# Row copy of the sign weights loaded whole, sums of squares ahead of the last rope rotation, all high halves on ScalarE

## The chip, the cores and the metric

The kernel runs on the eight cores of one Trainium2 chip, one batch element on each core; the weights are copied to every core. A core has TensorE (PE), VectorE (DVE), ScalarE (ACT), GpSimd (POOL) and SyncE (SP, which here only issues transfers). The metric is the device time in microseconds of the slowest of the eight cores.

## The reference

Per batch element: `x` is 224 x 1024, `ctx` is 750 x 1024, `seg` holds one position in the context for each of the 224 rows.

```python
x = x + xattn(layernorm(x), ctx, seg)      # attention to a window of 9 context rows
x = x + ffn(layernorm(x))                  # one matmul with a binarized weight

def xattn(q, kv, seg):
    kv_c, q_c = kv @ W_kvc, q @ W_dq                       # 256 and 384 columns
    q_nope, q_rope = q_c @ W_uq, rope(q_c @ W_qr)          # 16 heads of 128 and 64
    k_nope, v, k_rope = kv_c @ W_uk, kv_c @ W_uv, rope(kv_c @ W_kr)
    scores = (q_nope . k_nope + q_rope . k_rope) / sqrt(192)
    good = (k_id <= seg) & (k_id >= seg - 8)               # else -1e30
    return (softmax(scores) @ v) @ W_o

def ffn(x):                                                # weight: 1024 x 1024 (out, in)
    alpha = mean(abs(weight), axis=1)
    return x @ (where(weight >= 0, 1, -1) * alpha).T + bias
```

## The kernel before

All engines run programs of their own, written out by hand and tied together by counted semaphores. There is no planner: each engine works strictly in the order of its program.

Products that need more than one pass are made from a high half (a rounded copy in the type fp32r) and a low half (the rest), each a matmul operand. So most matrices are split into two halves before TensorE takes them.

The stages, in order of time:

1. *Table* (to about 36 us). For six chunks of 125 context rows, TensorE forms `kv_c` and the rope keys. For each chunk VectorE multiplies the rope part by cosine and sine (`row_rotate`, L754 to L766), GpSimd combines it, and ScalarE stores the row to a table in device memory.
2. *Layernorm and query down-projection*. ScalarE squares the centred x (L447). VectorE adds the squares (`norm_sqsum`, L666 to L672) into TMP. TensorE does the first third of `q_c` (m = 0 of L1063), with the transposes and the rope matmul of the last chunk in between; then, at m = 1, it waits for the sum of squares and for the last rotation, and sums TMP over partitions (L1070). In VectorE's program `row_rotate(NC - 1)` stands ahead of `norm_sqsum(0)` (L785, L786).
3. *Query loop* over eight pairs of heads; GpSimd gathers key tiles from the table meanwhile.
4. *Attention* over 16 tiles of 14 queries. The gathered keys G lie in one SBUF area of 16 tiles of 640 columns; `pv_mm` counts the tiles whose weighted sums TensorE has made, after which a tile is free.
5. *Value projection*, 8 units `uv`, and *output projection*, 32 units `wo` (L1247 to L1274).
6. *Second layernorm and the binarized matmul*, from the last `wo` unit to the end.

Weights come in units of 128 x 512 (256 KB for `uv` and `wo`) through eight slots: SyncE loads unit u when TensorE has used unit u - 8 (`w_used`). For a `wo` unit the high half is a copy and the low half a subtraction. Which engine makes them is listed in HI_BY and LO_BY (L76 to L80): for even `wo` units ScalarE makes the high half (L436) and GpSimd the low half (L357); for odd units VectorE makes both (L639, L642).

The binarized matmul needs the weight twice. The signs come from `ff` (8 loads of 512 KB, one ahead of every third `wo` unit from `wo` 8 on, L337), passed by VectorE through `signs` (L943). The mean magnitudes `alpha` come from a copy by rows, `ffn`, 8 loads of 512 KB into FFR, which lies over freed key tiles: seven slots, the first seven loads are issued after the last `uv` load, each when the tiles below it are free; the eighth reuses slot 0 and is issued ahead of `wo` 10, once the first magnitude is made (L326 to L332). ScalarE makes a magnitude by one Abs with a running sum (`magnitude`, L577 to L580), one after every second `wo` unit from `wo` 7 on (L615 to L617).

VectorE's program in the output projection (L945 to L966) goes by v = 0 to 7: low halves up to unit 9 + 3v, then a sign pass. Ahead of unit 25 it also adds the first half of the output into X (`add_output`, two additions, L933) and forms part of the sum for the mean, XSUM. XSUM lies in the same SBUF area, at columns 7168 to 8064.

```python
FFR_SLOTS = 2 * KD * N * 2 // D          # = 7 ; slot m is columns 1024 m to 1024 (m + 1)
for m in range(KD):                      # ScalarE, KD = 8, NW = 8
    split(at("wo", NW - 1 + 2 * m))      # its high halves up to wo 7, 9, 11, ...
    magnitude(m)
```

Of the kernel before, what the change touches and what calls it, by code (L numbers as in the profile page):

```python
# [19 lines left out]
B, N, D = 8, 224, 1024  # L20
# [9 lines left out]
WIN = LOOKBACK + 1  # L30
# [3 lines left out]
NGRP = N // QG  # L34
NT = NGRP // GPT
TQ = GPT * QG
ROWS_S = H * QG
PAIRS = H // 2
KD, KC, KV = D // 128, QC // 128, KVC // 128
# [5 lines left out]
TW = LO + KVC  # L45
# [10 lines left out]
NW = 8  # L56
# [12 lines left out]
FF_LOADS = 8  # L69
FF_FROM = [INDEX[("wo", NW + 3 * i)] for i in range(FF_LOADS)]  # L70
FFR_FROM = INDEX[("uv", 0)] + NW
FFR_SLOTS = 2 * KD * N * 2 // D


RAW = ("dq", "uq", "qr")
HI_BY, LO_BY = [], []  # L76
for kind_, i_ in UNITS:
    odd = i_ % 2 == 1
    HI_BY.append(None if kind_ in RAW else "pool" if kind_ == "uv" else "dve" if kind_ == "wo" and odd else "act")
    LO_BY.append(None if kind_ in RAW else "dve" if kind_ == "wo" and odd else "pool")  # L80


# [8 lines left out]
def at(kind, i):  # L91
    return INDEX[(kind, i)]
# [24 lines left out]
PW = P_OH + GPT * ROWS_S  # L117
# [27 lines left out]
def program(nc, x, ctx, seg, segg, kvc, kr, dq, uq, uk, qr, uv, wo, ff, ffn, bias, cst, pre, out):  # L145
# [5 lines left out]
    with es:  # L151
# [8 lines left out]
        def sem(name):  # L160
            return es.enter_context(nc.semaphore(name))
# [15 lines left out]
        FF_N = KD * D  # L177
# [18 lines left out]
        PROD = GF[:, 3 * KD * N:4 * KD * N].rearrange("p (k n) -> p k n", k=KD)  # L196
        XSUM = GF[:, o:o + 4 * N].rearrange("p (k n) -> p k n", k=4)
        o += 4 * N
        FFR = GF[:, 0:FFR_SLOTS * D].rearrange("p (b n) -> p b n", b=FFR_SLOTS)
        PRE = GF[:, o:o + PW]  # L200
        PEN = [GF[0:QG, o + PW + NGRP * WIN * i:o + PW + NGRP * WIN * (i + 1)].rearrange("p (g j) -> p g j", j=WIN) for i in range(3)]
        assert G_EARLY * TW <= o
        assert o + PW + 3 * NGRP * WIN <= NT * TW and FFR_SLOTS * D <= 4 * KD * N and PAIRS // 2 * TW <= o


        QC_N, NOPE_N, RSP_N = KC * N, 8 * N, 4 * N
# [51 lines left out]
        g_dma = [sem(f"g_dma{i}") for i in range(NT)]  # L258
        row_dma = [sem(f"row_dma{i}") for i in range(NR)]
        ff_dma = [sem(f"ff_dma{i}") for i in range(FF_LOADS)]  # L260
        ffr_dma = [sem(f"ffr_dma{i}") for i in range(FFR_SLOTS)]
        names = (
            "clear qr_clear qr_lo_pool pt_clear idx_seg idx_mm idx_chain idx_ready mask_ready perm_ready "
            "tab_mm row_full row_hi row_lo row_t_mm row_t rope_mm row_rt row_rope mean_mm mean_hi mean_lo mean_clear "
# [32 lines left out]
        def _(sp):  # L297
# [25 lines left out]
            for c in range(4, NC):  # L323
                ctx_load(c)
            for u in range(len(UNITS)):
                for m in range(KD):  # L326
                    if u == FFR_FROM + (0 if m < FFR_SLOTS else NW + 2):
                        if m < FFR_SLOTS:
                            sp.wait_ge(S["pv_mm"], -(-(m + 1) * D // TW))
                        else:  # L330
                            sp.wait_ge(S["alpha_abs"], m - FFR_SLOTS + 1)
                        sp.dma_start(FFR[:, m % FFR_SLOTS, :], ffn[:, D * m:D * (m + 1)]).then_inc(ffr_dma[m % FFR_SLOTS], 16)  # L332
                if u in FF_FROM:
                    i = FF_FROM.index(u)
                    part = slice(FF_N // FF_LOADS * i, FF_N // FF_LOADS * (i + 1))
                    sp.wait_ge(S["w_used"], at("uv", PAIRS - 1) + 1)
                    sp.dma_start(FFW[:, part], ff[:, part]).then_inc(ff_dma[i], 16)  # L337
                unit(u)
# [87 lines left out]
        def _(act):  # L426
# [149 lines left out]

            def magnitude(m):  # L577

                act.wait_ge(ffr_dma[m % FFR_SLOTS], 16 * (m // FFR_SLOTS + 1))
                act.activation(FFR[:, m % FFR_SLOTS, :], FFR[:, m % FFR_SLOTS, :], ACT.Abs, accum_out=ALPHA[:, m:m + 1]).then_inc(S["alpha_abs"], 1)  # L580

            for t in range(NT - 1):
                keys_high(t + 1)
# [29 lines left out]
                if h % 2 and h >= 5:  # L613
                    split(at("uv", h // 2 - 2) + NW)
            for m in range(KD):  # L615
                split(at("wo", NW - 1 + 2 * m))
                magnitude(m)  # L617
            split(len(UNITS))
            act.activation(preload[:, :], eps[:, :], ACT.Sqrt)
            for i in range(NG):  # L620
# [8 lines left out]
        def _(dve):  # L629
# [138 lines left out]
            for c in range(NC):  # L768
                e = c % 2
                if c:  # L770
                    row_rotate(c - 1)
                dve.wait_ge(S["row_hi"], c + 1)
                dve.tensor_tensor(ROW[0:CK, c % NR, KVC:2 * KVC], PS[0:CK, 6 + e, 0:KVC], ROW[0:CK, c % NR, 0:KVC].bitcast(f32),  # L773
                                  ALU.subtract).then_inc(S["row_lo"], 1)
                if c == 2:
                    segments()
                    x_sums()
                if c == 3:
                    window_mask(0)
                    for i in range(NG):  # L780
                        norm_center(0, i, 2)
                if c == 4:
                    window_mask(1)
                    key_index()
            row_rotate(NC - 1)  # L785
            norm_sqsum(0)  # L786
            norm_rstd(0)

            def query_scale(m):
# [148 lines left out]
            def signs(v):  # L938

                part = slice(D * v, D * (v + 1))  # L940
                if D * v % (FF_N // FF_LOADS) == 0:
                    dve.wait_ge(ff_dma[D * v // (FF_N // FF_LOADS)], 16)
                dve.tensor_scalar(R1[:, part], FFW[:, part], 0.0, 0.5, ALU.is_ge, ALU.subtract).then_inc(S["ff_sign"], 1)  # L943

            for v in range(KD):  # L945
                unit = NW + 3 * v + 1
                if unit > H + 7:
                    split(at("wo", H + 7))
                    if v and unit - 3 <= H + 7:

                        dve.wait_ge(S["w_used"], at("wo", H - 1) + 1)
                        add_output(0, 0, 4, 4)
                        dve.wait_ge(S["x_add"], 1)
                        dve.tensor_tensor(XSUM[:, 0:2, :], X[:, 0:2, :], X[:, 2:4, :], ALU.add).then_inc(S["x_chain"], 1)
                split(at("wo", unit))
                signs(v)
# [410 lines left out]
```

## Time and profile before

| | |
|---|---|
| time, median of 3 runs | 236.05 us (232.83 to 239.36) |
| time of the profiled execution | 238.0 us |
| its span, slowest core (2) | 236.2 us |
| spans of the eight cores | 219.5 to 236.2 us |
| busy, core 2: PE, DVE, ACT, POOL | 202.7, 147.8, 111.2, 85.4 us |

The page shows one execution on the slowest core. An engine's busy share is a mean over stages; where a stage ends, it is the last wait that counts. Times in the rows are microseconds from the start of the span. PE is a matmul, PEld the load of its weights; PEclk is the clock granted to TensorE as a share of 2.4 GHz, so that 0.50 is 1.2 GHz and a mean between 0.50 and 1.00 is a stretch with both. DMA share is the mean busy share of the core's 16 DMA engines. A releaser in brackets is what ended the idle time of the engine ahead of that instruction.

### The profile page before, as it was taken

Reading aid. Unit: us, or ns where it says so; the run is one execution under the profiler, and the core shown is the slowest. Engines: PE = TensorE matmul, PEld = TensorE weight load, DVE = VectorE, ACT = ScalarE, POOL = GpSimd, SP = SyncE. Lnnn points to the kernel's source line nnn. Section 1 sums busy time; section 2 is a strip of 40 time slices with the busy share of each in tenths; the row PEclk is TensorE's granted clock in tenths of the full one; section 3 lists DMA queues with packets and bytes.
Section 4 is the critical chain, followed back from the end, with each engine's and each line's share of the span. In section 5 each row is a group of like instructions: output and inputs, shape, how many; then the busy total and the mean of one; then the engine's idle time right before and its main releaser. Section 6 shows DMA issues by size and latency. Waiting matters only on the chain.

```text
span 236.2 us, 3835 instructions; the slowest of 8 cores (219.5 to 236.2 us)
## 1 busy us (share of the span) xinstructions
PE 202.7 (86%) x1312; PEld 187.2 (79%) x1312; DVE 147.8 (63%) x334; ACT 111.2 (47%) x271; POOL 85.4 (36%) x86
## 2 busy tenths in 40 slices
PE   0699998799899997899999965999969984697993
PEld 0588887699899997799899855999858874696993
DVE  0002784723876949357777896377348899935675
ACT  0222235401775647767888964364237433202460
POOL 9702111205565753599800000044225475100413
PEclk9999999799999999999999998599999999599998
DMA  5999933356898898350253340246999996000004
GB/s 106 293 301 338 338 123 106 113 161 170 265 289 274 288 290 288 106 163 3 92 178 97 99 154 11 86 138 167 311 314 309 333 345 226 0 0 0 3 3 155
DMA packets 20617, 41.55 MB, mean 176 GB/s; under 512 B 2456, under 2 KB 8327, under 8 KB 20598
## 3 DMA queue, kind: packets, MB, share of 16 engines
q1 hardware_dynamic: 16746, 33.23, 44.2%
q0 software_dynamic: 1280, 5.24, 7.6%
q10 hardware_dynamic: 2572, 2.83, 4.1%
q8 instruction: 11, 0.18, 0.3%
q14 instruction: 8, 0.07, 0.1%
HBM read 38.46 MB, written 2.84 MB: 175 GB/s over the span
## 4 chain that ended last, share of the span: by engine, by line
PE 49%; DVE 25%; DMA 14%; issue 5%; ACT 5%; POOL 1%; ACTq 0%; POOLq 0%; DVEq 0%
PE ps L1047 9%; PE ps L1115 8%; DMA w_raw<-in_wo 7%; PE ps L1249 6%; PE ps L1078 4%; DMA w_raw<-in_uk 4%; PE ps L990 4%; PE ps L992 3%; PE ps L991 3%; DMA split_f<-in_ctx 3%; DVE probs_t L889 3%; DVE split L895 3%; PE ps L1250 3%; PE ps L1287 2%; DVE split L943 1%
## 5 line engine op out<-in xcount | busy, mean ns | idle before, releaser
L357 POOL TENSOR_TENSOR w_low<-w_raw,w_high 128x512 fp32r<-128x512 f32 x32 | 43.1, 1349 | 84.5 <-ACT w_high L436 83.9
L1249 PE MATMUL ps<-heads_split,w_high 128*128 128x448 f32 x128 | 44.0, 396 | 8.3 <-DVE w_low L642 7.3
L1249 PEld LDWEIGHTS ps<-heads_split,w_high 128*128 128x128 f32 x128 | 25.1, 196 | 13.0 <-DVE w_low L642 8.1
L1250 PE MATMUL ps<-heads_split,w_low 128*128 128x224 f32 x128 | 34.8, 272 | 0.0
L1047 PE MATMUL ps<-split_f 128*125 128x256 f32 x96 | 25.9, 412 | 7.9 <-DMA split_f<-in_ctx 7.9
L436 ACT ACTIVATE w_high<-w_raw 128x512 fp32r<-128x512 f32 x24 | 15.1, 631 | 31.2 <-DMA w_raw<-in_wo 23.4
L1115 PE MATMUL ps<-parts,w_raw 128*128 128x224 f32 x144 | 28.6, 353 | 0.0
L1047 PEld LDWEIGHTS ps<-split_f 128*125 128x125 f32 x96 | 18.4, 204 | 10.6 <-DMA split_f<-in_ctx 7.9
L1115 PEld LDWEIGHTS ps<-parts,w_raw 128*128 128x128 f32 x144 | 26.6, 190 | 0.1
L1250 PEld LDWEIGHTS ps<-heads_split,w_low 128*128 128x128 f32 x128 | 25.6, 200 | 0.0
L639 DVE CAST w_high<-w_raw 128x512 fp32r<-128x512 f32 x16 | 13.5, 842 | 9.9 <-DMA w_raw<-in_wo 9.9
L382 POOL DMA_INDIRECT gathered_split<-key_table,idx x16 | 15.6, 974 | 3.9 <-issue 2.9
L1287 PE MATMUL ps<-gathered_split,split 128*128 128x224 f32 x128 | 15.1, 276 | 1.2 <-ACT gathered_split L443 1.0
L1287 PEld LDWEIGHTS ps<-gathered_split,split 128*128 128x128 f32 x128 | 14.6, 192 | 1.7 <-issue 1.3
L1176 PE MATMUL ps<-split,parts_split 128*128 128x224 f32 x96 | 14.7, 288 | 0.0
L378 POOL TENSOR_TENSOR gathered<-parts 125x64 f32<-125x64 f32 x12 | 4.8, 416 | 27.4 <-DVE parts L763 27.4
L642 DVE TENSOR_TENSOR w_low<-w_raw,w_high 128x512 fp32r<-128x512 f32 x16 | 14.1, 882 | 0.6
L773 DVE TENSOR_TENSOR gathered_split<-ps,gathered_split 125x256 fp32r<-125x256 f32 x6 | 2.5, 424 | 16.8 <-ACT gathered_split L478 16.8
L889 DVE TENSOR_TENSOR probs_t<-ps,probs_t 64x112 fp32r<-64x112 f32 x32 | 8.7, 271 | 6.4 <-ACT probs_t L570 6.0
L1176 PEld LDWEIGHTS ps<-split,parts_split 128*128 128x128 f32 x96 | 12.0, 192 | 0.2
L1078 PE MATMUL ps<-gathered,w_raw 128*128 128x224 f32 x48 | 11.4, 394 | 0.4 <-DVE parts L763 0.4
L990 PE MATMUL ps<-split,w_high 128*128 128x224 f32 x32 | 10.5, 327 | 1.4 <-DVE split L895 1.4
(163 smaller groups left out, 486.8 us busy)
## 6 DMA issues: line engine op xcount, KB each, us to landing
w_raw<-in_wo SPq DMA_DIRECT2D x32, 256.0 KB, 6.6
gathered<-in_ffn SPq DMA_DIRECT2D x8, 512.0 KB, 3.5
split_f<-in_ff SPq DMA_DIRECT2D x8, 512.0 KB, 7.9
w_raw<-in_uq SPq DMA_DIRECT2D x16, 192.0 KB, 5.1
split_f<-in_ctx SPq DMA_DIRECT2D x5, 500.0 KB, 12.4
w_raw<-in_uk SPq DMA_DIRECT2D x8, 256.0 KB, 4.3
w_raw<-in_uv SPq DMA_DIRECT2D x8, 256.0 KB, 5.9
w_raw<-in_dq SPq DMA_DIRECT2D x6, 256.0 KB, 13.6
```

Source lines behind the costliest of these rows:

```text
L357: pool.tensor_tensor(WLO[:, u % NW, 0:WIDTH[u]], WRAW[:, u % NW, 0:WIDTH[u]], WHI[:, u % NW, 0:WIDTH[u]].bitcast(f32), ALU.subtract).then_ ...
L382: pool.indirect_dma_start(out=G[:, t, :].bitcast(f32), out_offset=None, in_=table, in_offset=bass.IndirectOffsetOnAxis(ap=IDX[:, t:t + 1], ...
L436: act.activation(WHI[:, u % NW, 0:WIDTH[u]], WRAW[:, u % NW, 0:WIDTH[u]], ACT.Copy).then_inc(S["w_hi_act"], 1)
L889: ins = dve.tensor_tensor(PT[half, t % PTR, 1, :, g, :], PS[half, pt_bank(t), 0:ROWS_S].rearrange("p (h q) -> p h q", q=QG), PT[half, t % ...
L990: pe.matmul(out_, whi, xhi, start=first, stop=False)
L1047: last = pe.matmul(PS[0:CK, 6 + e, 0:KVC], CTX[:, c, CK * k:CK * (k + 1)], KVW[:, k, :], start=(k == 0), stop=(k == KD - 1))
L1078: last = pe.matmul(psn(qc_bank[m]), raw_tile(u, t % 4), CEN[:, k, :], start=(k == 0), stop=(k == KD - 1))
L1115: last = pe.matmul(dst, raw_tile(u, k), QCF[:, k, :], start=(k == 0), stop=(k == KC - 1))
L1176: pe.matmul(dst, KT[:, t % KTR, zk, w, :], queries, start=False, stop=False)
L1249: pe.matmul(out_, whi, x2, start=first, stop=False)
L1250: return pe.matmul(out_[:, 0:N], wlo, x2[:, 0:N], start=False, stop=final)
L1287: return pe.matmul(psn(ff_bank[m]), w, Y[:, k, z, :], start=(k == 0 and z == 0), stop=(k == KD - 1 and z == 1))
```

## The change

Three edits.

1. The row copy gets eight slots, so that FFR covers columns 0 to 8192 and with them XSUM and the first columns of the constants behind it. All eight loads are issued in a row after the last `uv` load, load m when ceil((m + 1) 1024 / 640) tiles are free: 12 for m = 6, 13 for m = 7. The loads count on the semaphores of the sign loads, so `signs` waits for 32 instead of 16. ScalarE makes the magnitudes in the order 7 to 0, one after each `wo` unit from 7 to 14, and VectorE waits for the first of them before it writes XSUM.
2. VectorE adds the squares before it rotates the last chunk.
3. ScalarE makes the high halves of the odd `wo` units too; VectorE keeps their low halves.

```diff
-FFR_SLOTS = 2 * KD * N * 2 // D
...
-    HI_BY.append(None if kind_ in RAW else "pool" if kind_ == "uv" else "dve" if kind_ == "wo" and odd else "act")
+    HI_BY.append(None if kind_ in RAW else "pool" if kind_ == "uv" else "act")
...
-        FFR = GF[:, 0:FFR_SLOTS * D].rearrange("p (b n) -> p b n", b=FFR_SLOTS)
+        FFR = GF[:, 0:KD * D].rearrange("p (b n) -> p b n", b=KD)
...
-                for m in range(KD):
-                    if u == FFR_FROM + (0 if m < FFR_SLOTS else NW + 2):
-                        if m < FFR_SLOTS:
-                            sp.wait_ge(S["pv_mm"], -(-(m + 1) * D // TW))
-                        else:
-                            sp.wait_ge(S["alpha_abs"], m - FFR_SLOTS + 1)
-                        sp.dma_start(FFR[:, m % FFR_SLOTS, :], ffn[:, D * m:D * (m + 1)]).then_inc(ffr_dma[m % FFR_SLOTS], 16)
+                if u == FFR_FROM:
+                    for m in range(KD):
+                        sp.wait_ge(S["pv_mm"], -(-(m + 1) * D // TW))
+                        sp.dma_start(FFR[:, m, :], ffn[:, D * m:D * (m + 1)]).then_inc(ff_dma[m], 16)
...
-                act.wait_ge(ffr_dma[m % FFR_SLOTS], 16 * (m // FFR_SLOTS + 1))
-                act.activation(FFR[:, m % FFR_SLOTS, :], FFR[:, m % FFR_SLOTS, :], ACT.Abs, accum_out=ALPHA[:, m:m + 1]).then_inc(S["alpha_abs"], 1)
+                act.wait_ge(ff_dma[m], 16)
+                act.activation(FFR[:, m, :], FFR[:, m, :], ACT.Abs, accum_out=ALPHA[:, m:m + 1]).then_inc(S["alpha_abs"], 1)
...
-                split(at("wo", NW - 1 + 2 * m))
-                magnitude(m)
+                split(at("wo", NW - 1 + m))
+                magnitude(KD - 1 - m)
...
+            norm_sqsum(0)
             row_rotate(NC - 1)
-            norm_sqsum(0)
             norm_rstd(0)
...
-                    dve.wait_ge(ff_dma[D * v // (FF_N // FF_LOADS)], 16)
+                    dve.wait_ge(ff_dma[D * v // (FF_N // FF_LOADS)], 32)
...
+                        dve.wait_ge(S["alpha_abs"], 1)
                         dve.tensor_tensor(XSUM[:, 0:2, :], X[:, 0:2, :], X[:, 2:4, :], ALU.add).then_inc(S["x_chain"], 1)
```

## Rows read from the trace of the kernel before

**Rows 1.** Spans and granted clock of all cores, two of eight
```profile
core 2: 236.2 us, clock 0.960
...
core 6: 231.7 us, clock 0.956
```

**Rows 2.** Timeline of PE on core 2: start, us, instruction [idle before, releaser]
```profile
42.98 0.84 PE L1070 MATMUL ps<-tmp,consts 128*128 128x224 f32 x2 [1.92 <-DVE tmp L672]
...
43.62 7.72 PE L1078 MATMUL ps<-gathered,w_raw 128*128 128x224 f32 x32
```

**Rows 3.** Windows of core 2: stretch, busy by engine (instructions), PEclk, DMA share, GB/s
```profile
44.00:46.00 2.00, 2.00 (x7) 1.82 (x6) 1.62 (x2) 1.97 (x4) 0.00 (x0) 0.50 0.24 67
```

**Rows 4.** Timeline of PE on core 0, the same matmuls
```profile
43.49 6.22 PE L1078 MATMUL ps<-gathered,w_raw 128*128 128x224 f32 x32
```

**Rows 5.** Timeline of PE on core 2 in the output projection
```profile
160.37 0.36 PE L1249 MATMUL ps<-heads_split,w_high 128*128 128x448 f32 x1
...
170.17 0.38 PE L1249 MATMUL ps<-heads_split,w_high 128*128 128x448 f32 x1
...
177.07 0.47 PE L1249 MATMUL ps<-heads_split,w_high 128*128 128x448 f32 x1 [1.70 <-DVE w_low L642]
...
202.51 0.74 PE L1249 MATMUL ps<-heads_split,w_high 128*128 128x448 f32 x1 [4.89 <-DVE w_low L642]
```

**Rows 6.** Timeline of DVE on core 2 in the output projection
```profile
193.12 1.66 DVE L642 TENSOR_TENSOR w_low<-w_raw,w_high 128x512 fp32r<-128x512 f32 x1
...
194.70 2.19 DVE L933 TENSOR_TENSOR x_sb<-x_sb,ps 128x896 f32<-128x896 f32 x2
...
197.47 1.76 DVE L943 TENSOR_SCALAR split<-split_f 128x1024 fp32r<-128x1024 f32 x1
...
199.15 1.48 DVE L639 CAST w_high<-w_raw 128x512 fp32r<-128x512 f32 x1
...
213.75 1.27 DVE L933 TENSOR_TENSOR x_sb<-x_sb,ps 128x448 f32<-128x448 f32 x2 [4.98 <-PE ps L1250]
```

**Rows 7.** Windows of core 2 in the output projection
```profile
174.00:180.00 6.00, 4.07 (x23) 3.37 (x24) 3.85 (x5) 2.09 (x4) 1.31 (x1) 1.00 1.00 330
...
204.00:210.00 6.00, 6.00 (x31) 5.62 (x30) 4.64 (x10) 0.00 (x0) 0.00 (x0) 0.74 0.00 0
```

**Rows 8.** Timeline of DVE on core 2 around the last rope rotation
```profile
37.01 0.42 DVE L773 TENSOR_TENSOR gathered_split<-ps,gathered_split 125x256 fp32r<-125x256 f32 x1 [0.18 <-ACT gathered_split L478]
...
40.44 0.36 DVE L763 TENSOR_TENSOR parts<-ps,consts 125x64 f32<-125x64 f32 x2 [3.01 <-PE ps L1034]
```

**Rows 9.** Timeline of ACT on core 2, the squares
```profile
34.49 1.70 ACT L447 ACTIVATE gathered<-gathered 128x1792 f32<-128x1792 f32 x1 [0.39 <-issue]
```

**Rows 10.** Waits of the DMA queue, 20 to 95 us: total, times, longest
```profile
SPq L310 <- PE ps L1115: 21.6, 24, 2.0
```

**Rows 11.** Timeline of the DMA queue of SP on core 2, the row loads
```profile
111.48 27.95 SPq L332 DMA_DIRECT2D gathered<-in_ffn  x7
...
164.96 0.33 SPq L332 DMA_DIRECT2D gathered<-in_ffn  x1
```

**Rows 12.** Instructions on w_raw, 145-205 us: ns min/median/max, first, last start
```profile
L639 DVE CAST w_high<-w_raw x15: 411/427/1553, 155.6 to 204.0; 128x512 fp32r<-128x512 f32 x15
...
L642 DVE TENSOR_TENSOR w_low<-w_raw,w_high x15: 691/693/1789, 156.0 to 204.5; 128x512 fp32r<-128x512 f32 x15
...
L357 POOL TENSOR_TENSOR w_low<-w_raw,w_high x16: 1262/1297/1791, 154.4 to 200.6; 128x512 fp32r<-128x512 f32 x16
```

**Rows 13.** Timeline of ACT on core 2 in the output projection
```profile
168.87 0.63 ACT L436 ACTIVATE w_high<-w_raw 128x512 fp32r<-128x512 f32 x1 [3.94 <-DMA w_raw<-in_wo]
...
170.36 0.19 ACT L580 ACTIVATION_READ_ACCUMULATOR gathered<-gathered 128x1 f32 x1
...
196.27 0.63 ACT L436 ACTIVATE w_high<-w_raw 128x512 fp32r<-128x512 f32 x1 [3.42 <-DMA w_raw<-in_wo]
```

**Rows 14.** Timeline of PE on core 6 in the output projection
```profile
177.59 0.47 PE L1249 MATMUL ps<-heads_split,w_high 128*128 128x448 f32 x1 [2.05 <-POOL w_low L357]
```

More of the change, by code:

```diff
@@ L202, in program @@
         assert G_EARLY * TW <= o
-        assert o + PW + 3 * NGRP * WIN <= NT * TW and FFR_SLOTS * D <= 4 * KD * N and PAIRS // 2 * TW <= o
+        assert o + PW + 3 * NGRP * WIN <= NT * TW and PAIRS // 2 * TW <= o
         QC_N, NOPE_N, RSP_N = KC * N, 8 * N, 4 * N
@@ L260, in program @@
         ff_dma = [sem(f"ff_dma{i}") for i in range(FF_LOADS)]
-        ffr_dma = [sem(f"ffr_dma{i}") for i in range(FFR_SLOTS)]
         names = (
```

## The prediction

> **What bounds the kernel now.** I read the page first, then the spans of the eight cores, the chain of work that ended last, busy time by windows, and the timelines of single engines in the two places where the change acts. The time is that of the slowest core. The profiled execution took 238.0 us for a span of 236.2 on core 2, so 1.8 us lie around the span; it stands 2 us above the median of the runs shown (236.05). The sum below is made against 238.0. The next core, 6, ends 4.5 us earlier [rows 1], so whatever helps core 2 alone is worth 4.5 us and no more: both cores have to be followed.
>
> TensorE decides nearly everything. What costs time is where it stands still, and what its clock does behind such a stand. Two places matter here.
>
> The first is in the middle of the query down-projection. TensorE has finished the first third and wants to sum the squares over partitions (L1070). It idles 1.92 us until VectorE has added them up [rows 2]. Behind that gap the clock is granted at 0.50 (1.2 GHz) for some microseconds [rows 3]. The matmuls of L1078 then take 7.72 us on core 2 [rows 2], and 6.22 us on core 0, which has the same gap and keeps its full clock [rows 4]. The half clock comes on cores 1, 2, 3 and 6; all eight have the idle time.
>
> The second is the output projection, 32 units of `wo`. At full clock the 32 tile steps of units 0 to 7 start from 160.37 to 170.17, so 31 steps take 9.80 us: 0.316 a step, 1.27 a unit [rows 5]. All 32 units would take 40.5 us and end at 201. On core 2 they end at 213.75, where VectorE's last addition stops waiting [rows 6]. Lost on the way: 1.70 us ahead of unit 11 and 4.89 us ahead of unit 25, both waiting for a low half made by VectorE [rows 5], and slow units behind the second: units 25 to 31 take 213.75 - 202.51 = 11.2 us where full clock needs 8.9. The granted clock in that stretch is 0.74 [rows 7].
>
> VectorE is late at unit 25 because it works in order. Between the end of low half 23 (194.78) and the start of unit 25 (202.51) lie two additions into X (2.19 us), the sum for the mean, a sign pass (1.76), the cast of 25 and its low half [rows 6]: 7.7 us, where TensorE needs 2.5 for units 23 and 24. In the same stage the transfers are full: DMA share 1.00 at 330 GB/s [rows 7].
>
> **The change, part by part.**
>
> *Sums of squares first.* VectorE finishes the last row's low half at 37.01 + 0.42 = 37.43, and then waits until 40.44 for the matmuls of the last rope rotation [rows 8]. ScalarE's squares are ready at 34.49 + 1.70 = 36.19 [rows 9]. The three additions ran from 40.80, the end of the rotation's multiplies, to 42.98, the start of L1070: 2.2 us. Moved, they run from 37.43 to about 39.6, inside the idle time, 0.8 us ahead of the rotation. So the rotation, GpSimd's combination and the row store behind it are not delayed; if that cover were gone, they would slip by what is missing, at most 2.2 us. Gain: the 1.92 us of idle time on each core, and the half clock where it followed it, 7.72 - 6.22 = 1.50. The bounds are 0 (taken up by a later wait) and 3.4. I take 3.4 on cores 2 and 6: the weight loads of the loop behind wait for TensorE's matmuls, 24 issues of them [rows 10], so they move forward with it.
>
> *Row copy whole.* One 512 KB load leaves the output projection. SyncE now issues it as the eighth behind the seven others, whose last wait ends at 111.48 + 27.95 = 139.4; the one removed went out at 164.96 [rows 11]. It waits for 13 tiles of weighted sums instead of 12. Queued behind it is the load of `wo` 0, which waits for the first value unit and so for all 16 tiles: nothing is held up. At 330 GB/s [rows 7] its 0.52 MB take 1.6 us out of the full stretch; bounds 0 and 1.6, I take 1.6 because the share is 1.00. The new wait of VectorE's mean sum for one magnitude is free: that magnitude is made thirty microseconds earlier. So are the doubled counts of the sign waits, since the row loads have landed long before.
>
> *ScalarE makes all high halves.* VectorE loses 16 casts, 0.43 us each by the median and up to 1.55 [rows 12]: 6.8 us at least. ScalarE gains 16 at 0.63. Its magnitudes now follow units 7 to 14 one by one instead of every second unit, and a high half with its magnitude takes from 168.87 to 170.55, 1.68 us a unit [rows 13], against TensorE's 1.27: over seven units ScalarE falls 2.9 us behind. Behind its queue stand VectorE's and GpSimd's low halves, and TensorE behind them. Three paths then compete on core 2, in times of the old trace. ScalarE: unit 8 lands at 168.87; 7 x 1.68 + 0.63 gives the high half of unit 15 at 181.3; with a low half of 0.69 [rows 12] and 17 units of 1.27 the end is 203.6. Transfers: unit 26 landed at 196.27 [rows 13], less 1.6 is 194.7; plus 0.63 for the high half, 1.30 for GpSimd's low half and six units of 1.27, 204.2. TensorE alone: 201. I take 204.2, so 9.5 us come off.
>
> How long VectorE's own work takes is the open price: a cast took 0.41 or up to 1.55, a low half 0.69 or up to 1.79, in step with GpSimd's operations [rows 12]. The Trainium skill, "SBUF — State Buffer", section "SBUF: two separate sides", says that VectorE and GpSimd share a port pair as an exclusive lock, and that the one that comes second waits out the whole instruction. By that rule the 16 low halves of GpSimd still find VectorE instructions to hold, so only the bare 0.43 us a cast comes back, not the waits; its result is the first rival below.
>
> *Sum.* Core 2: 238.0 - 3.4 - 9.5 = 225.1. Core 6: 231.7 + 1.8 = 233.5, less the same 3.4 in front; its one large stall is 2.05 us behind GpSimd's low half of a late unit [rows 14], behind the row load that goes away; 233.5 - 3.4 - 2.05 = 228.0. Core 6 becomes the slowest: **228 us**.
>
> **The rivals.**
>
> *VectorE is still late at unit 25.* If its passes go on waiting behind GpSimd, the 7.7 us shrink only by one cast of at most 1.5, to 6.2. Low half 23 comes perhaps 2.8 us sooner (the transfer's 1.6 and casts), at 192.0, so unit 25 can start at 198.2, and the end is 207.1; with the 2.3 us of half clock seen behind the old stall, 209.4. Core 2 then gives 238.0 - 3.4 - 4.3 = 230.3. For it speaks the long form of nearly every second pass in this stage; against it, that 16 passes fewer are there to be hit.
>
> *Only the transfers count.* The front gain is taken up by a later DMA wait, and the units are paced by landings: core 6 loses only the 1.6, 231.9. For it speaks the DMA share of 1.00; against it, that the largest stall of core 2 is VectorE's.
>
> *Slower: ScalarE's magnitudes stop TensorE and it stays at half clock.* The place is units 9 to 15. Each unit at half clock costs another 1.27 us, so from 228 it takes seven units to come back to 236, and ten to reach 241, 2% slower. For it speaks the 0.50 behind a gap of only 1.92 us [rows 2, 3]; against it, that behind a gap of 4.89 us seven units lost 2.3 us together, so the clock came back within them. The Trainium skill, "TensorE: Matmul & The Clock Gate", section "HAM oscillation — how this bites in real kernels", tells of kernels that wait for each tile and pay the clock each time; in this trace the 1.70 us stall ahead of unit 11 leaves the clock at 1.00 over 174 to 180 us [rows 7].
>
> *The change does not do what it says*: the eighth load goes out behind the last tile and lands with the first `wo` units. Then 1.6 us are lost again: 229.6.
>
> **How the numbers follow.** Forecast 0.58, VectorE still late 0.20, transfers only 0.12, slower by half clock 0.06, load not hidden 0.04. A measurement of this kernel tells about 2% from no change, 231.3 to 240.8 here. The forecast (225 to 230 by itself), most of the first rival and the last lie below 231.3; the second rival lies above it: faster 0.75, same 0.19, slower 0.06. The range goes from 224, where core 6 also gets back its other clock losses, to 232.5, just beyond the second rival.
>
> **What would show it.** L1070 starts without idle time and the squares' sums lie between 37 and 40 us; all eight row loads are issued before the first `wo` load; no 512 KB load of the row copy between 150 and 200 us; the wait ahead of unit 25 is below 1 us; ScalarE's high halves of units 9 to 15 follow each other at 1.7 us. It is wrong if the stall ahead of unit 25 stays above 2 us, if new stalls behind ScalarE appear at units 10 to 15 with a granted clock near 0.5, or if the query loop starts earlier and the attention does not.

## Result and profile after

The changed kernel takes 227.01 us by the median of four runs (226.73 to 229.09), the kernel before 235.64 beside it (232.83 to 239.36): a ratio of 0.965, 95% interval 0.955 to 0.975. Forecast were 228.0 us and "faster". Disturbed executions (among them three of 245 to 250 us) are left out of every ratio, median and range here. The lines of the code moved up by 4 or 5: L1070 is now L1066, L1078 is L1074, L1249 and L1250 are L1245 and L1246, L642 is L637, L357 is L352, L436 is L431.

The profiled execution took 226.73 us, its slowest core 224.9. Spans and granted clock of the cores, four of eight:

```profile
core 0: 217.0 us, clock 0.998
...
core 2: 224.9 us, clock 0.970
...
core 4: 224.3 us, clock 0.962
...
core 6: 218.6 us, clock 0.997
```

Core 6, forecast as the slowest, ends 6.3 us before core 2. Cores 2 and 4 end the kernel; the other six lie between 217.0 and 220.4.

**Front.** The timeline of PE on core 2, answering [rows 2]:

```profile
41.86 0.62 PE L1066 MATMUL ps<-tmp,consts 128*128 128x224 f32 x2
42.31 6.22 PE L1074 MATMUL ps<-gathered,w_raw 128*128 128x224 f32 x32
```

The bracket with 1.92 us of idle time is gone, and the 32 matmuls behind it take 6.22 us instead of 7.72. The windows view of core 2, the stretch of [rows 3], has PEclk 1.00 in its third column from the end, where it was 0.50:

```profile
44.00:46.00 2.00, 2.00 (x12) 2.00 (x12) 1.86 (x5) 1.06 (x3) 0.00 (x0) 1.00 0.56 188
```

The timeline of DVE on core 2 shows why. The three additions of the squares (L663 to L667) stand ahead of the rotation (L758), which still waits 0.91 us for its matmuls, so it is not late:

```profile
38.26 1.10 DVE L663 TENSOR_TENSOR gathered<-gathered 128x896 f32<-128x896 f32 x1
39.40 0.62 DVE L665 TENSOR_TENSOR gathered<-gathered 128x448 f32<-128x448 f32 x1
40.06 0.39 DVE L667 TENSOR_TENSOR tmp<-gathered 128x224 f32<-128x224 f32 x1
41.35 0.36 DVE L758 TENSOR_TENSOR parts<-ps,consts 125x64 f32<-125x64 f32 x2 [0.91 <-PE ps L1030]
```

**Row copy.** The timeline of SP's queue on core 2, answering [rows 11]: all eight loads have gone out ahead of the first `wo` load, and none comes later.

```profile
108.10 29.43 SPq L327 DMA_DIRECT2D gathered<-in_ffn  x8
147.07 2.89 SPq L308 DMA_DIRECT2D w_raw<-in_wo  x2
```

**Output projection.** The timeline of PE on core 2, answering [rows 5]. The first line is the first matmul of `wo` 0, the fourth the last tile step of `wo` 31:

```profile
158.24 0.36 PE L1245 MATMUL ps<-heads_split,w_high 128*128 128x448 f32 x1
...
174.10 0.47 PE L1245 MATMUL ps<-heads_split,w_high 128*128 128x448 f32 x1 [0.50 <-POOL w_low L352]
...
193.37 0.47 PE L1245 MATMUL ps<-heads_split,w_high 128*128 128x448 f32 x1 [1.65 <-DVE w_low L637]
...
202.02 0.38 PE L1245 MATMUL ps<-heads_split,w_high 128*128 128x448 f32 x1
```

From 158.4 to 202.2 (the low halves' matmuls of the first and last step) are 43.8 us, before 52.9. A wait of 1.65 us is left ahead of unit 25, where 4.89 stood. The timeline of DVE, answering [rows 6], shows whose it is:

```profile
187.57 0.69 DVE L637 TENSOR_TENSOR w_low<-w_raw,w_high 128x512 fp32r<-128x512 f32 x1 [0.25 <-ACT w_high L431]
188.18 2.20 DVE L928 TENSOR_TENSOR x_sb<-x_sb,ps 128x896 f32<-128x896 f32 x2
190.41 0.62 DVE L950 TENSOR_TENSOR gathered<-x_sb 128x448 f32<-128x448 f32 x1
190.96 0.69 DVE L938 TENSOR_SCALAR split<-split_f 128x1024 fp32r<-128x1024 f32 x1
191.56 3.45 DVE L637 TENSOR_TENSOR w_low<-w_raw,w_high 128x512 fp32r<-128x512 f32 x2
```

From the end of low half 23 (188.26) to the start of unit 25 (193.37) pass 5.1 us, before 7.7. VectorE has no idle time in them: low half 25 is the first of the last line's two, which took 3.45 us together where two of the short form take 1.4. On the eight cores the wait ahead of unit 25 is 0 to 1.97 us, above 1.6 on cores 2, 3 and 5. One other wait is as long: 1.76 us ahead of unit 14 on core 1, where ScalarE had waited 1.58 us for that unit's load.

**Where the time came from.** Core by core the profile of one execution says little, since other cores end last in the next. The mean over the eight cores, profile against profile (value start is VectorE's first low half of the attention's result, the projection goes from its first to its last tile step):

| mean of eight cores, us | before | after | gain |
|---|---|---|---|
| value start | 147.0 | 143.8 | 3.2 |
| value start to projection | 11.1 | 10.8 | 0.3 |
| projection | 47.2 | 42.8 | 4.5 |
| span | 228.2 | 220.2 | 8.0 |

What stands behind the projection takes 22.7 to 23.9 us on every core in both kernels.

**What is left on cores 2 and 4.** At the end of the attention TensorE runs at 1.2 GHz (granted 0.50) for some 13 us. The windows view of core 2 (PEclk is the third number from the end):

```profile
134.00:136.00 2.00, 1.14 (x9) 0.99 (x9) 1.92 (x6) 1.49 (x5) 0.00 (x0) 1.00 0.00 0
136.00:138.00 2.00, 2.00 (x11) 2.00 (x12) 1.85 (x6) 1.09 (x2) 0.00 (x0) 0.58 0.65 180
...
148.00:150.00 2.00, 2.00 (x11) 2.00 (x11) 0.39 (x1) 0.72 (x2) 0.00 (x0) 0.50 0.43 131
150.00:152.00 2.00, 2.00 (x19) 2.00 (x18) 1.11 (x3) 1.07 (x3) 0.00 (x0) 1.00 0.46 131
```

What TensorE did there, by the timeline of PE on core 2: it waited again and again, three times for VectorE's low halves of the last probabilities (`probs_t`), then for that of the last weighted sums (`split`, L890).

```profile
134.09 0.38 PE L1194 MATMUL ps<-consts,parts 112*128 112x112 f32 x2 [0.75 <-DVE probs_t L884]
...
135.91 0.37 PE L986 MATMUL ps<-probs_t,gathered_split 128*128 128x224 f32 x1 [0.76 <-DVE probs_t L884]
...
139.88 0.55 PE L986 MATMUL ps<-probs_t,gathered_split 128*128 128x224 f32 x1 [1.04 <-DVE probs_t L884]
...
144.17 0.53 PE L986 MATMUL ps<-split,w_high 128*128 128x224 f32 x1 [1.39 <-DVE split L890]
```

Core 0 has the same waits (0.75, 0.76, 1.14 and 1.38 us) and is granted 1.00 throughout. It starts the projection at 152.4, core 2 at 158.4; of these 6.0 us, 1.4 were there already at the wait of 0.76 us (134.49 and 135.91). So, by this estimate, the half clock costs core 2 some 4.6 us.

### The profile page after: what moved, and what is told of

It reads as the page before. It is cut to its first block, busy times and chain, and to the rows that moved or that the text cites. A ratio compares the mean times of both kernels' runs of the same rounds, so it can differ in the third digit from the quotient of the medians.

```text
span 224.9 us, 3836 instructions; the slowest of 8 cores (217.0 to 224.9 us)
## 1 busy us (share of the span) xinstructions
PE 199.4 (89%) x1312; PEld 185.8 (83%) x1312; DVE 135.7 (60%) x318; ACT 120.3 (53%) x287; POOL 83.6 (37%) x86
## 4 chain that ended last, share of the span: by engine, by line
PE 48%; DVE 20%; DMA 17%; ACT 6%; issue 6%; POOL 3%; ACTq 0%; POOLq 0%
PE ps L1043 9%; DMA w_raw<-in_wo 6%; PE ps L1111 6%; PE ps L1245 5%; PE ps L986 4%; PE ps L988 4%; PE ps L1074 4%; PE ps L987 4%; DMA w_raw<-in_uk 4%; DMA split_f<-in_ctx 4%; DMA gathered_split<-key_table,idx 3%; DVE probs_t L884 3%; PE ps L1246 2%; PE ps L1283 2%; DVE split L890 2%
## 5 line engine op out<-in xcount | busy, mean ns | idle before, releaser
L352 POOL TENSOR_TENSOR w_low<-w_raw,w_high 128x512 fp32r<-128x512 f32 x32 | 43.0, 1348 | 80.0 <-ACT w_high L431 79.3
L1245 PE MATMUL ps<-heads_split,w_high 128*128 128x448 f32 x128 | 41.2, 378 | 2.5 <-DVE w_low L637 1.6
L431 ACT ACTIVATE w_high<-w_raw 128x512 fp32r<-128x512 f32 x40 | 25.0, 629 | 19.2 <-DMA w_raw<-in_wo 11.3
L1246 PE MATMUL ps<-heads_split,w_low 128*128 128x224 f32 x128 | 34.0, 266 | 0.0
L1245 PEld LDWEIGHTS ps<-heads_split,w_high 128*128 128x128 f32 x128 | 24.0, 188 | 5.8 <-DVE w_low L637 1.9
L1043 PEld LDWEIGHTS ps<-split_f 128*125 128x125 f32 x96 | 18.4, 204 | 11.5 <-DMA split_f<-in_ctx 8.8
L637 DVE TENSOR_TENSOR w_low<-w_raw,w_high 128x512 fp32r<-128x512 f32 x16 | 15.6, 979 | 16.0 <-ACT w_high L431 15.9
L1246 PEld LDWEIGHTS ps<-heads_split,w_low 128*128 128x128 f32 x128 | 24.4, 191 | 0.0
L373 POOL TENSOR_TENSOR gathered<-parts 125x64 f32<-125x64 f32 x12 | 3.6, 319 | 28.4 <-DVE parts L758 28.4
L986 PE MATMUL ps<-probs_t,gathered_split 128*128 128x224 f32 x32 | 10.9, 339 | 1.8 <-DVE probs_t L884 1.8
L890 DVE TENSOR_TENSOR split<-ps,split 128x448 fp32r<-128x448 f32 x16 | 9.9, 624 | 2.0 <-ACT split L570 1.6
```

The costliest lines, as they stand in the source:

```text
L352: pool.tensor_tensor(WLO[:, u % NW, 0:WIDTH[u]], WRAW[:, u % NW, 0:WIDTH[u]], WHI[:, u % NW, 0:WIDTH[u]].bitcast(f32), ALU.subtract).then_ ...
L431: act.activation(WHI[:, u % NW, 0:WIDTH[u]], WRAW[:, u % NW, 0:WIDTH[u]], ACT.Copy).then_inc(S["w_hi_act"], 1)
L637: dve.tensor_tensor(WLO[:, u % NW, 0:WIDTH[u]], WRAW[:, u % NW, 0:WIDTH[u]], WHI[:, u % NW, 0:WIDTH[u]].bitcast(f32), ALU.subtract).then_i ...
L986: pe.matmul(out_, whi, xhi, start=first, stop=False)
L1043: last = pe.matmul(PS[0:CK, 6 + e, 0:KVC], CTX[:, c, CK * k:CK * (k + 1)], KVW[:, k, :], start=(k == 0), stop=(k == KD - 1))
L1245: pe.matmul(out_, whi, x2, start=first, stop=False)
```

## Experiments

Each is the changed kernel with the edit shown, unless it says otherwise. Times are medians, each compared with runs of the kernel before on the same chip.

**One part undone at a time.** Theory: each of the three edits pays on a path of its own, so each, undone, gives its price back. Rival: two of them open the same wait, and one alone would have done. First the order of the sums:

```diff
-            norm_sqsum(0)
             row_rotate(NC - 1)
+            norm_sqsum(0)
```

> The changed kernel with only the second edit undone: the sums of squares stand behind the last rope rotation again. If the front gain is real and carried to the end, the wait of 1.9 us ahead of the sum over partitions is back on all eight cores and the half clock (granted 0.5 around 44 to 46 us) on about half of them: 228.5 to 230.5 us, 1.5 to 3.5 above the changed kernel. If a later DMA wait takes the front gain up, the wait is back and the time stays at 227.

229.28 us (228.49 to 230.25), ratio 0.969 (0.962 to 0.976): 2.3 us above the change by medians, with intervals that overlap. The profile is clearer. The wait is back on all eight cores, and the mean value start is 146.7 against 143.8, so 2.9 us are lost and nothing later takes them up. Half clock behind the wait came on cores 0 and 3 only, not on four. The timeline of PE and the window on core 0:

```profile
43.95 0.62 PE L1066 MATMUL ps<-tmp,consts 128*128 128x224 f32 x2 [1.91 <-DVE tmp L667]
```

```profile
46.00:48.00 2.00, 2.00 (x7) 1.82 (x6) 1.86 (x5) 1.15 (x3) 0.00 (x0) 0.50 0.36 101
```

Second, the high halves of odd units back on VectorE:

```diff
-    HI_BY.append(None if kind_ in RAW else "pool" if kind_ == "uv" else "act")
+    HI_BY.append(None if kind_ in RAW else "pool" if kind_ == "uv" else "dve" if kind_ == "wo" and odd else "act")
```

> The changed kernel with only the third edit undone: VectorE casts the odd output-projection units again, the row copy stays whole. If VectorE's order ahead of unit 25 was the cost, TensorE's wait there goes from 1.65 us back to 3 to 5 on most cores, the projection (42 to 44 us from first to last unit) grows by 3 to 6 us, and the time is 230 to 233. If the transfers paced the stage, the projection grows by less than 1 and the time is 227 to 228.

229.63 us (228.45 to 231.3), ratio 0.973 (0.957 to 0.989), 2.6 above the change. The wait ahead of unit 25 is 1.16 to 3.64 us on the eight cores, and the mean projection 45.5 instead of 42.8. That is a little less than expected: only three cores reach 3 us. The timeline of DVE on core 3 (3.64 us) has the cast of unit 25 and its low half in their long forms, together 3.2 us:

```profile
186.51 1.50 DVE L634 CAST w_high<-w_raw 128x512 fp32r<-128x512 f32 x1
188.04 1.63 DVE L637 TENSOR_TENSOR w_low<-w_raw,w_high 128x512 fp32r<-128x512 f32 x1
```

Third, the row copy in seven slots as before (the kernel before with the other two edits):

```diff
-            row_rotate(NC - 1)
             norm_sqsum(0)
+            row_rotate(NC - 1)
...
-    HI_BY.append(None if kind_ in RAW else "pool" if kind_ == "uv" else "dve" if kind_ == "wo" and odd else "act")
+    HI_BY.append(None if kind_ in RAW else "pool" if kind_ == "uv" else "act")
```

> The kernel before with the second and third edit alone: seven slots, the eighth row load ahead of wo 10, a magnitude after every second unit. If the full transfers make that load cost its own time, the landings from wo 10 on are 1.6 us later and the time is 228 to 229. If the stage is paced by TensorE once VectorE is free, the load is hidden and the time is 227.

230.11 us (229.82 to 231.13), ratio 0.976 (0.966 to 0.985), 3.1 above the change, about twice the 1.6 forecast for this edit. More than the transfer of the load stands behind it. SyncE issues in order and holds the row load until the first magnitude is made: 2.9 us on core 6, 1.7 to 3.2 on the eight cores, and 0.4 to 2.3 in the kernel before. The waits of SP's queue on core 6 (us in total, times, longest):

```profile
SPq L332 <- ACT gathered L580: 2.9, 1, 2.9
```

The row load goes out at 163.51, and the load of `wo` 10 behind it at 163.88, though TensorE was done with unit 2, whose slot it takes, at 161.5. Then low halves come late at units 10 to 13, and on the five cores with waits above 1 us there (up to 2.42) the half clock follows (means of 0.77 to 0.89 over the 15 us that hold it). How much of this is the held queue and how much the transfer was not separated. The timeline of PE and a window on core 6:

```profile
171.97 0.47 PE L1249 MATMUL ps<-heads_split,w_high 128*128 128x448 f32 x1 [1.63 <-POOL w_low L357]
...
175.32 0.47 PE L1249 MATMUL ps<-heads_split,w_high 128*128 128x448 f32 x1 [1.83 <-DVE w_low L642]
```

```profile
178.00:184.00 6.00, 6.00 (x23) 5.54 (x23) 3.04 (x5) 4.61 (x10) 2.56 (x2) 0.54 0.88 272
```

The three prices are 2.3, 2.6 and 3.1, together 8.0; the change brought 8.6 (235.64 - 227.01). The intervals of all three overlap that of the change, so no single price is sharp. The profiles, one execution each, say the same: the mean span of the eight cores is 3.5, 3.3 and 3.2 us above the 220.2 of the change. No edit was without effect, so the rival falls.

**The half clock at the end of the attention.** Filling TensorE's waits there with 17 matmuls on old keys, whose results nothing reads:

```diff
+            def fill(count, bank):
+                for _ in range(count):
+                    pe.matmul(PS[:, bank, 0:2 * N], IDENT_R[:, :], G[:, NT - 1, HI:HI + 2 * N], start=True, stop=True)
...
+                if n == NB - 2:
+                    fill(3, 1)
                 for t in range(BT * n, BT * (n + 1)):
                     probs_t(t)
                 if n == NB - 2:
                     weighted(NT - LAG)
+                    fill(3, 1)
+                else:
+                    fill(5, 0)
...
+            fill(6, 0)
             for i in range(PAIRS):
                 value(i)
```

> The changed kernel with 17 extra matmuls (448 columns, their result is never read) ahead of the waits of the last four attention tiles and of the value projection, where TensorE idles 0.7 to 1.4 us at a time. If that idleness is what brings the half clock to cores 2 and 4 from 136 to 150 us, no core shows it there any more and the slowest core ends some 5 us sooner: 221 to 224 us. If the half clock has another cause, it stays on one to four cores, and the time is 227 to 228.

226.19 us (224.96 to 227.14), ratio 0.956 (0.947 to 0.964). At the end of the attention the clock did as expected: 1.00 on all eight cores. The time did not follow by the 4.6 us, and stayed outside the 221 to 224 expected. Windows of core 2:

```profile
138.00:142.00 4.00, 3.85 (x29) 3.43 (x28) 2.43 (x6) 1.48 (x4) 0.00 (x0) 1.00 0.17 70
...
190.00:196.00 6.00, 6.00 (x30) 5.59 (x30) 4.26 (x7) 1.54 (x3) 1.26 (x1) 0.74 0.00 0
```

The timeline of PE on the same core:

```profile
188.37 0.47 PE L1255 MATMUL ps<-heads_split,w_high 128*128 128x448 f32 x1 [3.33 <-DVE w_low L637]
```

Ahead of unit 25 there are now 1.9 to 3.34 us on every core, the half clock comes behind them on five (0.74 above), and the mean projection has grown from 42.8 to 46.0. The gain was given back at VectorE's one crowded place.

**VectorE against GpSimd.** All low halves of `wo` on VectorE, so that GpSimd has nothing to do in the projection:

```diff
-    LO_BY.append(None if kind_ in RAW else "dve" if kind_ == "wo" and odd else "pool")
+    LO_BY.append(None if kind_ in RAW else "dve" if kind_ == "wo" else "pool")
```

> The changed kernel with the low halves of all 32 output-projection units on VectorE, so that GpSimd does nothing in that stage. If VectorE's long forms (a low half 0.69 alone and up to 1.77, a sign pass 0.68 and up to 1.79) are waits behind GpSimd's low halves, all of them vanish here: every low half at 0.69, every sign pass at 0.68. VectorE's low halves and sign passes together then take 32 x 0.69 + 8 x 0.68 = 27.5 us at least against 23.3 now. If the long forms have another cause, they stay, the low halves keep a mean near 0.98 and VectorE becomes the bound. The time is open between 224 and 231.

The time is open: 227.20 and 228.72 us, too few for an interval. What it was made for, it shows. The instructions that touch `w_raw` on core 2 (ns min/median/max, first and last start), first the changed kernel, which answers to [rows 12], then this one:

```profile
L352 POOL TENSOR_TENSOR w_low<-w_raw,w_high x16: 1282/1295/1819, 152.2 to 194.9; 128x512 fp32r<-128x512 f32 x16
L637 DVE TENSOR_TENSOR w_low<-w_raw,w_high x16: 676/693/1772, 153.6 to 197.8; 128x512 fp32r<-128x512 f32 x16
```

```profile
L637 DVE TENSOR_TENSOR w_low<-w_raw,w_high x32: 681/692/694, 154.6 to 199.6; 128x512 fp32r<-128x512 f32 x32
```

Without GpSimd beside it no low half takes longer than 694 ns; with it, up to 1772. The sign passes, up to 1.79 us in the changed kernel, take 0.69 each. The projection is no shorter for it (mean 43.0 against 42.8): the wait behind the additions now stands ahead of unit 24, whose low half VectorE makes too, with 0.97 to 1.85 us on all eight cores.

**The additions later.** They stand behind low half 25 instead of 23:

```diff
-                    split(at("wo", H + 7))
+                    split(at("wo", H + 9))
```

> The changed kernel with VectorE's additions of the first output half placed behind low half 25 instead of ahead of it. If the remaining wait ahead of unit 25 (1.65 us on the slowest core) is VectorE's order, it goes, and no new one of that size appears ahead of unit 27, whose weights land later. The slowest cores are those with half clock at the end of the attention, and they wait little at unit 25, so the time falls by 0 to 1.5: 225.5 to 227. If the wait is for the transfer, it stays.

227.19 us (225.99 to 229.26), ratio 0.960 (0.954 to 0.967): no change that can be told. The wait moved to unit 27, where it is 0.76 to 1.56 us; that was not expected. But with the 17 matmuls as well:

> The extra matmuls of the fill kernel (their result is never read) together with the additions behind low half 25. In the fill kernel the half clock at the end of the attention was gone on all cores, and a wait of 1.9 to 3.3 us ahead of unit 25 stood on every core, with half clock behind it on most. If that wait gave the gain back, it goes here, the projection takes 42 to 43.5 us on every core instead of 43.5 to 48, and the slowest core ends 3 to 4 us sooner: 221 to 223.5 us. If the transfers set unit 25, the time stays at 226.

223.57 us (222.66 to 224.84), ratio 0.946 (0.942 to 0.950), 3.4 us below the changed kernel. The largest wait is 1.4 us, the clock 1.00 from the attention to the last unit on all eight cores, the projection 43.0 to 43.8 us. Neither edit alone showed that. Moving the additions behind the last low half, again with the 17 matmuls, goes too far:

> As the kernel before in this list, with the additions behind the last low half instead of behind low half 25. If any work between two late low halves costs, this is the faster of the two by up to 1 us, 221 to 223 us; the additions then lie under TensorE's last units, and if that cover is too thin the end of the projection slips behind them by up to 2 us.

225.26 us (224.52 to 225.98), ratio 0.960 (0.949 to 0.971). The projection is the shortest of all (mean 41.8), but what follows it takes 24.8 to 27.2 us instead of 22.9. VectorE's additions and sums, 4.7 us in a row (189.18 to 193.86 on core 4, where the last tile step starts at 192.00), end too late for the second layernorm, TensorE waits for them (1.54 us there), and on five cores the half clock comes behind that wait. A window on core 4, behind its projection:

```profile
198.00:202.00 4.00, 4.00 (x19) 4.00 (x20) 2.87 (x6) 3.05 (x5) 2.42 (x2) 0.50 0.02 4
```

**ScalarE's queue.** The magnitudes one after every second unit, as before the change:

```diff
-                split(at("wo", NW - 1 + m))
+                split(at("wo", NW - 1 + 2 * m))
```

> The changed kernel, with ScalarE's magnitudes one after every second output unit (units 7, 9, ..., 21) instead of one after each of units 7 to 14; the row copy stays whole. If ScalarE's queue is what makes TensorE wait at units 9 to 15 (waits of 0.3 to 0.5 us behind low halves there, high halves 1.56 us apart), these waits vanish and the high halves of these units come 1.3 us apart; the projection then takes 1 us less on core 2. If ScalarE has room, nothing moves. Both theories give 226 to 228 us, since the largest wait (unit 25) is VectorE's and stays at 1 to 2 us. A third: a magnitude now stands ahead of the high halves of units 16 to 22 and makes VectorE's low halves there later, then the wait at unit 25 grows above 2 us and the time goes to 229.

227.31 us (224.85 to 227.41), ratio 0.969 (0.959 to 0.978); mean projection 42.4 against 42.8. The small waits at units 9 to 15 did not all vanish (0.17 to 0.67 us on seven cores, now mostly a few units later). ScalarE's queue is not what costs time. The run says something of the row copy too: with the copy whole and the magnitudes spaced as before the change, no wait above 0.67 us comes ahead of unit 20, so it is the row load ahead of `wo` 10, and not the spacing, that opened the waits of 2.42 us.

**All low halves on VectorE, with the 17 matmuls.**

> The changed kernel with 17 more matmuls in the gaps at the end of the attention (their results are never read) and with all low halves of wo on VectorE, none on GpSimd. Theory: two things bound the changed kernel, the half clock that comes with the gaps at the end of the attention, and VectorE's program at unit 25, where its passes wait out GpSimd's. With the matmuls alone the first went and the second grew to 1.9 to 3.3 us. If the second is GpSimd's doing, the wait at unit 25 stays below 2 us here although the projection starts early, the clock stays at 1.00 behind it, and the time is 223 to 225 us. Rival: VectorE has too much to do with 32 low halves of 0.69 us (22 us of 41, beside 8 sign passes and the additions); the wait at unit 25 is 2 to 3.5 us again and the time is 226 to 228.

224.97 us (224.38 to 226.54), ratio 0.959 (0.948 to 0.969). The wait behind the additions, here ahead of unit 24, is 1.19 to 1.86 us, where with GpSimd's low halves it was 1.9 to 3.34 ahead of unit 25; the mean projection is 44.1 against 46.0. So part of that wait was VectorE standing behind GpSimd and part its own work. The clock did not stay at 1.00 as expected: the half clock came behind these waits on cores 2, 4, 5 and 6. Against the other kernel with the 17 matmuls the time itself is not told apart (226.19, ranges overlap). With the additions behind low half 25 as well:

> The same as the run with the 17 matmuls and all low halves on VectorE, and besides the additions of the first half of the output stand behind the low half of unit 25 instead of unit 23. With GpSimd making the even low halves, matmuls and moved additions gave 223.57 us with waits of 1.1 to 1.4 us at unit 27. If VectorE's waits for GpSimd were what was left, the wait at unit 27 falls below 1 us here and the time is 222 to 223 us; if the 2.2 us of additions themselves are what is left, the wait stays at 1 to 2 us and the time at 223 to 225.

222.61 us (222.32 to 223.97), ratio 0.948 (0.938 to 0.958). The wait behind the additions, now ahead of unit 26, stays at 0.5 to 1.34 us, so the additions themselves are what is left; the time lies in the range of the other theory. The timeline of DVE on core 2 (low halves in their short form, two or three to a line):

```profile
181.53 2.20 DVE L928 TENSOR_TENSOR x_sb<-x_sb,ps 128x896 f32<-128x896 f32 x2
183.77 0.62 DVE L950 TENSOR_TENSOR gathered<-x_sb 128x448 f32<-128x448 f32 x1
184.31 0.69 DVE L938 TENSOR_SCALAR split<-split_f 128x1024 fp32r<-128x1024 f32 x1
184.92 1.29 DVE L637 TENSOR_TENSOR w_low<-w_raw,w_high 128x512 fp32r<-128x512 f32 x2
```

This and the one of 223.57 beat both kernels by their ranges (222.32 to 224.84 against 226.73 and more); which of the two is the faster was not settled (0.948 and 0.946 against the kernel before).

## Why the prediction was right, and where it was not

*The number* was off by 1.0 us in 227, but partly by luck: the core that it stood on, core 6, is 6.3 us faster than the slowest.

*Sums of squares first.* The mechanism is right in each of its parts: the wait gone, the sums between 38 and 40.5 us, the rotation still ahead of its data. Of the two terms, 1.92 came on all cores. The 1.50 for the half clock were taken as fixed on cores 2 and 6; with the edit undone the half clock came on cores 0 and 3. So it belongs to no core, and differs from one profile to the next. On core 2 the loop behind the wait (L1078, now L1074) ended at 48.53 instead of 51.34, so the front gave 2.8 of the 3.4.

*Row copy whole.* Right in what it does, mis-sized: 1.6 us forecast, 3.1 measured. The term counted transfer time only. The runs show SyncE's queue held for the first magnitude (1.5 us on core 2 and 2.3 on core 6 in the kernel before), low halves that come late behind that and the load, and half clock behind those waits.

*ScalarE makes all high halves.* The projection of core 2, up to VectorE's last addition, was forecast to last from 160.37 to 204.2, 43.8 us, and lasted from 158.24 to 202.53, 44.3; before it was 53.4. So 9.1 us came of the 9.5. The parts behind it differ: the wait ahead of unit 25 should have been below 1 us with the transfers as bound, and was 1.65, VectorE's (up to 1.97 on core 3). ScalarE's high halves with a magnitude between them follow each other at 1.56 us, forecast 1.68, as the timeline of ACT on core 2 shows beside [rows 13]:

```profile
166.79 0.61 ACT L431 ACTIVATE w_high<-w_raw 128x512 fp32r<-128x512 f32 x1
167.31 1.04 ACT L575 ACTIVATE gathered<-gathered 128x1024 f32<-128x1024 f32 x1
168.26 0.18 ACT L575 ACTIVATION_READ_ACCUMULATOR gathered<-gathered 128x1 f32 x1
168.35 0.62 ACT L431 ACTIVATE w_high<-w_raw 128x512 fp32r<-128x512 f32 x1
```

*The first rival, VectorE still late*, came in part. Its 6.2 us from low half 23 to unit 25 were 5.1, and its price on core 2 did not show in the sum, as TensorE's other waits were smaller. But its mechanism is the right one for what remains. The Trainium skill, "SBUF — State Buffer", section "SBUF: two separate sides", has VectorE and GpSimd exclude each other from a shared port pair for whole instructions. The trace agrees: 694 ns at most without GpSimd's work, up to 1772 beside it. What the prediction drew from it, that only the bare 0.43 us a cast comes back (6.8 us), did not hold. VectorE's casts, low halves and sign passes of this stage took 34.6 us before and 23.1 after, as means of the eight cores, so 11.5 came back: the casts had taken 11.1, their own waits included. The waits of the others stayed: the mean low half went from 959 to 903 ns (on core 2 from 882 to 979).

*The step that failed* is the last of the sum: "Core 6 becomes the slowest." Core 6 was given 3.4 and 2.05 us of gain and got 13.1 (231.7 to 218.6). Its value start fell by 7.6 us (150.9 to 143.3), of which 3.0 were there at L1066; then 1.7 came up to the projection, and 3.9 in it (46.1 to 42.2). What the prediction missed is the half clock at the end of the attention, which core 6 had before (0.50 over the ten us ahead of its value start) and cores 1, 2 and 4 had too. Set beside core 0, as above, it had cost core 6 some 4.6 us: 4.4 behind core 0 at the wait of 0.76 us, 9.0 at the projection. After the change cores 2 and 4 have it, and they set the time. Core 2 got 1.9 us at the value start instead of 3.4, as its half clock there began earlier and lasted longer (some 13 us instead of 7): it was forecast at 225.1 and took 226.7.

*The slower rival* did not come: in the projection no core stays at half clock (core 3 comes to a mean of 0.88 behind its 1.97 us). But half clock behind waits was real elsewhere. The Trainium skill, "TensorE: Matmul & The Clock Gate", section "HAM oscillation — how this bites in real kernels", describes a loop that pays the slow clock each time it has waited some 3 to 5 us for data. The end of the attention here agrees in kind, with shorter waits: 0.75 to 1.39 us on core 2, and 0.50 for 13 us.

*Chances.* "Faster by over 2%" at 0.75 came in, and the time lies inside the forecast's own 225 to 230.

What stays open: why, with the same waits, one core falls to half clock and the next doesn't; core 0 and core 2 above differ in nothing that these views show. And whether the 17 matmuls would help the kernel before was not tried.

## What to carry to other kernels

Where the time is that of the slowest core, sum the stages over all cores and look for what strikes each of them by chance; a sum made for the core that happened to be slowest explains the wrong core. An engine that works in order can have one crowded place (here VectorE's two additions between two low halves). With the 17 matmuls alone the gain further up arrived there as a longer wait, so relieve it in the same step, or the gain is given back. Two engines that slow each other are seen in the min/median/max of one instruction form; give the work of one to the other as a trial and the long form goes or stays.

## What the runs showed of the hardware

At the end of the attention TensorE waits five times, for 0.52 to 1.39 us. The granted clock around the value start was below 1.00 on 4 of 8 cores before, on 2 after, and on 3 to 7 of 8 in the six experiments that leave this stage as it is (late sums 6, high halves back 4, row copy back 3, all low halves on VectorE 7, additions later 6, magnitudes spaced 4). In the five kernels with the 17 matmuls it was 1.00 on all 40 cores. Work that nobody needs, put into short waits, was worth 3.4 us together with a small shift on VectorE.

Half clock also came behind waits of 1.2 to 4.9 us in the projection (the shorter ones two in a row) and of 1.9 in the front, again on some cores and not on others. From 40 to 120 us, with TensorE busy 75 to 77 of 80 us on every core, seven cores of the changed kernel were granted 1.00 side by side, core 7 a mean of 0.96.
